# Selective scan: decay in PSUM, two scans of two tiles per state, all of the drive product on GpSimd

## The diff under test

- The decay of the four tiles is written by ScalarE to PSUM banks 0 to 3, one copy only, no longer to two SBUF buffers. VectorE sets the first column of each bank to 0 once ahead of the loop.
- Each state is scanned by two instructions of two tiles (1,024 elements), with semaphores counted per pair of tiles. ScalarE may overwrite a pair's decay once the scan of that pair of the state before is done.
- GpSimd makes all four tiles of the drive product, in two instructions of two tiles; only the first pair of state 0 is made by VectorE.
- The turned state has one buffer (banks 4 and 5) where it had two (banks 0 to 3). The skip term is accumulated straight into the bank that collects the sum (bank 6); `y` is started from bank 7 before the first scan.
- Value products inside the loop all go to bank 7. None is left for after the loop (two were).

```diff
-            for n in range(NS):
-                if n < 2:
-                    pool.wait_ge(a_du, pool_tiles(n))
+            pool.wait_ge(a_du, ET)
+            for n in range(NS):
                 pool.wait_ge(a_B[n // B_CHUNK], 16)
-                need(pool, a_scan, n - 1)
-                tiles = pool_tiles(n)
-                nc.gpsimd.tensor_tensor(drive[:, n % 2, 0:tiles], du[:, 0:tiles, :],
-                                        bc(Brow[:, n, :].unsqueeze(1), [P, tiles, S]), ALU.mult
-                                        ).then_inc(a_drive_pool, 1)
+                for pair in range(PAIRS) if n else [1]:
+                    need(pool, a_scan, (n - 2) * PAIRS + pair + 1)
+                    tiles = slice(2 * pair, 2 * pair + 2)
+                    nc.gpsimd.tensor_tensor(drive[:, n % 2, tiles], du[:, tiles, :],
+                                            bc(Brow[:, n, :].unsqueeze(1), [P, 2, S]), ALU.mult
+                                            ).then_inc(a_drive_pool, 1)
...
+            act.wait_ge(a_restart, 1)
             for n in range(NS):
-                need(act, a_scan, n - 1)
-                for t in range(ET):
-                    e = nc.scalar.activation(decay[:, n % 2, t, 1:], delta[:, t, 1:], ACT.Exp,
-                                             scale=aneg[:, t * NS + n:t * NS + n + 1])
-                e.then_inc(a_decay, 1)
+                for pair in range(PAIRS):
+                    need(act, a_scan, (n - 1) * PAIRS + pair + 1)
+                    for t in (2 * pair, 2 * pair + 1):
+                        e = nc.scalar.activation(bank[t][:, 1:], delta[:, t, 1:], ACT.Exp,
+                                                 scale=aneg[:, t * NS + n:t * NS + n + 1])
+                    e.then_inc(a_decay, 1)
-                if n >= 2:
-                    weigh_state(n - 2)
+                if n:
+                    weigh_state(n - 1)
...
+            nc.vector.memset(psum[:, 0:ET * S].rearrange("p (t s) -> p t s", t=ET)[:, :, 0:1], 0.0).then_inc(a_restart, 1)
...
             for n in range(NS):
-                nc.vector.tensor_tensor_scan(state[:, n % 2].rearrange("p t s -> p (t s)"),
-                                             decay[:, n % 2].rearrange("p t s -> p (t s)"),
-                                             drive[:, n % 2].rearrange("p t s -> p (t s)"),
-                                             0.0, ALU.mult, ALU.add).then_inc(a_scan, 1)
-                if n + 1 < NS:
-                    drive_rest(n + 1)
-                if n == 0:
-                    nc.vector.tensor_copy(y[:, :], bank[7][:, :]).then_inc(a_y, 1)
-                else:
-                    add_state(n - 1)
+                for pair in range(PAIRS):
+                    dve.wait_ge(a_decay, n * PAIRS + pair + 1)
+                    dve.wait_ge(a_drive_pool, n * PAIRS + pair)
+                    tiles = slice(2 * pair, 2 * pair + 2)
+                    nc.vector.tensor_tensor_scan(state[:, n % 2, tiles].rearrange("p t s -> p (t s)"), decay(pair),
+                                                 drive[:, n % 2, tiles].rearrange("p t s -> p (t s)"),
+                                                 0.0, ALU.mult, ALU.add).then_inc(a_scan, 1)
+                    if n and pair == 0:
+                        add_state(n - 1)
...
             for n in range(NS):
-                for j in range(TT):
-                    if n >= 2:
-                        pe.wait_ge(a_y if j else a_ysc, n)
-                    for t in range(ET):
-                        i = nc.tensor.transpose(bank[2 * (n % 2) + j][:, t * P:(t + 1) * P], ...)
-                    i.then_inc(a_turn, 1)
+                for pair in range(PAIRS):
+                    pe.wait_ge(a_scan, n * PAIRS + pair + 1)
+                    for j in range(TT):
+                        if pair == 0:
+                                pe.wait_ge(*((a_y, n + 1) if j else (a_ysc, n)))
+                        for t in (2 * pair, 2 * pair + 1):
+                            i = nc.tensor.transpose(bank[TURNED[j]][:, t * P:(t + 1) * P], ...)
+                    if pair == 0 and n:
+                        sum_state(n - 1)
+                if n + V_EARLY < 2 * NP:
                     half_values(n + V_EARLY)
```

More of the change, by code:

```diff
@@ L33 @@
 CONVOLVED = (0, 1, 3, 2)
-def pool_tiles(n):
-    return 3 if n else 2
+PAIRS = ET // 2
 FFN_ORDER = (1, 0)
@@ L79 @@
 V_EARLY = 3
-V_LATE = 2 * NP - 2
-V_BANKS = (5, 2, 3), (7, 5, 6), (6, 7)
+V_BEFORE = (5, 4)
+TURNED = 4, 5
+Y_SUM, V_BANK = 6, 7
 def value_bank(i):
-    if i < V_EARLY:
-        return V_BANKS[0][i]
-    return V_BANKS[1][(i - V_EARLY) % len(V_BANKS[1])] if i < V_LATE else V_BANKS[2][i - V_LATE]
+    return V_BEFORE[i] if i < len(V_BEFORE) else V_BANK
 VALUE_BEFORE = {i: max((j for j in range(i) if value_bank(j) == value_bank(i)), default=None) for i in range(2 * NP)}
@@ L216, in build @@
     ysc = sb("ysc", [P, 2, DI])
-    decay = sb("decay", [P, 2, ET, S])
     drive = sb("drive", [P, 2, ET, S])
@@ L225, in build @@
     u = sb("u", [P, ET, S])
-    assert sb.at <= middle - (V_EARLY + 1) // 2 * 4 * ST * HW
+    assert sb.at <= middle - value_bytes
     zgate = xn
@@ L283, in build @@
     B_rows = nc.dram_tensor("B_rows", (NS, S), F32, kind="Internal").ap()
-    bank = [nc.alloc_psum_tensor(f"bank{i}", [P, 512], F32) for i in range(8)]
+    psum = nc.alloc_psum_tensor("bank", [P, 8 * 512], F32)
+    bank = [psum[:, i * 512:(i + 1) * 512] for i in range(8)]
+    decay = lambda pair: psum[:, pair * 2 * S:(pair + 1) * 2 * S]
     sem = nc.alloc_semaphore
@@ L293, in build @@
      a_xdps, a_xdbl, a_dt, a_abs, a_relu, a_exp, a_one, a_lost, a_rl, a_ln, a_delta, a_du, a_xdTps, a_xdT, a_relu_act, a_Bout,
-     a_decay, a_drive_pool, a_drive_dve, a_scan, a_turn, a_tap, a_y, a_ysc, a_ysum, a_gated, a_x) = (
+     a_restart, a_decay, a_drive_pool, a_drive_dve, a_scan, a_turn, a_tap, a_y, a_ysc, a_ysum, a_gated, a_x) = (
         sem("a_" + s) for s in
@@ L297, in build @@
          "xdps", "xdbl", "dt", "abs", "relu", "exp", "one", "lost", "rl", "ln", "delta", "du", "xdTps", "xdT", "relu_act",
-         "Bout", "decay", "drive_pool", "drive_dve", "scan", "turn", "tap", "y", "ysc", "ysum", "gated", "x"))
+         "Bout", "restart", "decay", "drive_pool", "drive_dve", "scan", "turn", "tap", "y", "ysc", "ysum", "gated", "x"))
     a_delta_pool = sem("a_delta_pool")
@@ L490, in _ @@
             nc.gpsimd.memset(minus_half[:, :], -0.5).then_inc(zeroed, 1)
-            for s in range(2):
-                nc.gpsimd.memset(decay[:, s, :, 0:1], 0.0).then_inc(zeroed, 1)
             nc.gpsimd.memset(ones_col[:, :], 1.0).then_inc(zeroed, 1)
-            pool.wait_ge(zeroed, 6)
+            pool.wait_ge(zeroed, 4)
             nc.gpsimd.affine_select(out=ident[:, :], in_=ident[:, :], compare_op=ALU.not_equal, fill=1.0, base=0,
@@ L662, in convolved @@
                     nc.scalar.activation(u[:, t, :], u[:, t, :], ACT.Silu).then_inc(a_u, 1)
-            act.wait_ge(zeroed, 6)
+            act.wait_ge(zeroed, 4)
             for i in range(3):
@@ L705, in weigh_state @@
                 act.wait_ge(a_turn, (n + 1) * TT + 1)
-                need(act, a_ysum, n)
-                nc.scalar.activation(ysc[:, (n + 1) % 2, :], bank[2 * (n % 2)][:, :], ACT.Copy,
+                need(act, a_ysum, n - 1)
+                nc.scalar.activation(ysc[:, n % 2, :], bank[TURNED[0]][:, :], ACT.Copy,
                                      scale=xdT[:, 0, DR + NS + n:DR + NS + n + 1]).then_inc(a_ysc, 1)
@@ L712, in value_out @@
                 act.wait_ge(a_vps, i + 1)
[L713 to L717, removed]
                 nc.scalar.activation(raw_values(i // 2)[:, i % 2 * 2 * HW:(i % 2 + 1) * 2 * HW], bank[value_bank(i)][:, :],
@@ L722, in _ @@
             act.wait_ge(a_xdT, 1)
+            act.wait_ge(a_restart, 1)
             for n in range(NS):
-                need(act, a_scan, n - 1)
-                for t in range(ET):
-                    if n == 0:
-                        delta_ready(act, t)
-                    e = nc.scalar.activation(decay[:, n % 2, t, 1:], delta[:, t, 1:], ACT.Exp,
-                                             scale=aneg[:, t * NS + n:t * NS + n + 1])
-                e.then_inc(a_decay, 1)
-                if n == 0:
-                    act.wait_ge(a_turn, 1)
-                    nc.scalar.activation(ysc[:, 0, :], bank[6][:, :], ACT.Copy).then_inc(a_ysc, 1)
-                if n >= 2:
-                    weigh_state(n - 2)
-                for i in range(V_EARLY) if n == 1 else [n - 2 + V_EARLY] if 0 <= n - 2 < V_LATE - V_EARLY else []:
+                for pair in range(PAIRS):
+                    need(act, a_scan, (n - 1) * PAIRS + pair + 1)
+                    for t in (2 * pair, 2 * pair + 1):
+                        if n == 0:
+                            delta_ready(act, t)
+                        e = nc.scalar.activation(bank[t][:, 1:], delta[:, t, 1:], ACT.Exp,
```

(92 more changed lines are left out.)

## The program it belongs to

```python
delta = softplus(dt_proj(x_dbl[:, :16]) + dt_proj_b)      # 512 channels x 512 positions
A = -exp(A_log)                                           # 512 channels x 16 states
def step(state, xs):
    d_t, B_t, C_t, u_t = xs
    dA = exp(d_t[..., None] * A)                          # the decay
    state = state * dA + (d_t * u_t)[..., None] * B_t[:, None, :]     # the drive product is added
    y_t = einsum('be n,bn->be', state, C_t)
y = (y + D * u) * silu(z)
...
v = (encoder_hidden_states @ Wv)                          # value products of the later attention
```

## Baseline

| | before |
|---|---|
| time, median of 3 runs | 509.37 us (508.15 to 509.64) |
| span of the profiled execution, slowest core | 505.4 us |
| VectorE busy over the span | 385.4 us (76%) |
| TensorE matmuls busy | 395.5 us (78%) |
| GpSimd busy | 269.3 us (53%) |
| ScalarE busy | 255.2 us (51%) |
| the 16 scans, busy | 106.9 us, mean 6.682 us |
| share of the scan's line in the chain of work that ended last | 18% |
| first scan starts, last scan starts | 56.24 us, 177.24 us |

### Profiler output for the unedited kernel

One profiled execution on the slowest core, in us unless ns is written; L12 is line 12 of the kernel. 1 busy time (PEld: TensorE's weight loads), 2 busy tenths in 40 slices (PEclk: granted clock), 3 DMA queues, 4 the chain that ended last, 5 costly groups with the idle time before them and its releaser, 6 DMA issues.

```text
span 505.4 us, 6166 instructions; the slowest of 8 cores (496.1 to 505.4 us)
## 1 busy us (share of the span) xinstructions
PE 395.5 (78%) x2236; PEld 326.1 (65%) x2236; DVE 385.4 (76%) x466; ACT 255.2 (51%) x398; POOL 269.3 (53%) x159
## 2 busy tenths in 40 slices
PE   5785457464844489888898898988988979779997
PEld 2235345343532357777787797987987769669996
DVE  2989999999999984645767968878778764954443
ACT  3466435353544424445647657757766665243330
POOL 1747545353535711788656656686786423706540
PEclk9877777889695579999999989999999989968888
DMA  8958000000000006464216262123230003333301
GB/s 214 311 185 224 2 0 0 0 1 0 1 0 0 0 7 181 132 183 166 64 42 170 68 202 67 61 62 84 64 141 27 0 1 126 125 126 125 126 1 42
DMA packets 9103, 42.08 MB, mean 83 GB/s; under 512 B 976, under 2 KB 1104, under 8 KB 7408
## 3 DMA queue, kind: packets, MB, share of 16 engines
q1 hardware_dynamic: 9072, 41.68, 26.7%
HBM read 41.12 MB, written 0.56 MB: 82 GB/s over the span
## 4 chain that ended last, share of the span: by engine, by line
DVE 42%; PE 32%; issue 9%; POOL 7%; ACT 6%; DMA 2%; SPq 1%; DVEq 0%; ACTq 0%; POOLq 0%
DVE state L1058 18%; PE bank L374 11%; PE bank L1687 8%; POOL f_w L518 3%; PE bank L1461 3%; ACT f_w L648 3%; POOL f_raw L512 2%; DMA f_raw<-ffn_w 2%; DVE c_kms L1114 2%; DVE c_max L1186 2%; DVE c_pT L1128 2%; DVE c_kss L1110 2%; PE bank L1497 2%; PE bank L1546 2%; DVE drive L1036 1%
## 5 line engine op out<-in xcount | busy, mean ns | idle before, releaser
L1058 DVE TENSOR_TENSOR_SCAN state<-decay,drive 128x2048 f32<-128x2048 f32 x16 | 106.9, 6682 | 0.1
L556 POOL TENSOR_TENSOR drive<-du,Brow 128x1536 f32<-128x1536 f32 (+1 forms) x16 | 59.0, 3691 | 65.1 <-DVE state L1058 63.3
L1461 PE MATMUL bank<-ident,state 128*128 128x128 f32 x128 | 26.5, 374 | 60.7 <-DVE state L1058 60.7
L1461 PEld LDWEIGHTS bank<-ident,state 128*128 128x128 f32 x128 | 20.8, 191 | 71.3 <-DVE state L1058 71.3
L728 ACT ACTIVATE decay<-delta,aneg 128x511 f32<-128x511 f32 x64 | 41.1, 711 | 46.1 <-DVE state L1058 44.6
L596 POOL TENSOR_TENSOR e_w<-e_raw,e_w 128x2048 fp32r<-128x2048 f32 (+1 forms) x9 | 40.8, 4532 | 36.0 <-ACT e_w L859 36.0
L1687 PEld LDWEIGHTS bank<-e_xT,e_w 128*128 128x128 f32 x384 | 51.3, 211 | 0.9 <-issue 0.2
L1687 PE MATMUL bank<-e_xT,e_w 128*128 128x256 f32 x384 | 51.7, 299 | 0.0
L402 POOL TENSOR_TENSOR c_w<-c_raw,c_w 128x1024 fp32r<-128x1024 f32 (+1 forms) x24 | 48.7, 2031 | 0.0
L591 POOL TENSOR_SCALAR c_p<-c_p,c_rsum 128x512 f32<-128x512 f32 x32 | 22.9, 729 | 31.6 <-DVE c_rsum L1198 31.6
L1497 PE MATMUL bank<-f_xT,f_w 128*128 128x256 f32 x264 | 34.1, 286 | 6.2 <-POOL f_w L518 6.2
(11 more groups left out here) (189 smaller groups left out, 939.0 us busy)
## 6 DMA issues: line engine op xcount, KB each, us to landing
e_raw<-expert_w SPq DMA_DIRECT2D x8, 1536.0 KB, 8.2
f_raw<-ffn_w SPq DMA_DIRECT2D x11, 768.0 KB, 5.0
c_raw<-attn_w SPq DMA_DIRECT2D x16, 512.0 KB, 3.7
Brow<-B_rows SPq DMA_DIRECT2D x4, 1024.0 KB, 9.7
c_raw<-attn_w SPq DMA_DIRECT2D x8, 256.0 KB, 3.2
v_w_first<-value_w SPq DMA_DIRECT2D x1, 1536.0 KB, 17.6
state<-x_gate SPq DMA_DIRECT2D x1, 1024.0 KB, 10.6
ctxT<-ctxT SPq DMA_DIRECT2D x2, 256.0 KB, 3.6
```

The lines of the kernel that those rows point to most:

```text
L556: nc.gpsimd.tensor_tensor(drive[:, n % 2, 0:tiles], du[:, 0:tiles, :], bc(Brow[:, n, :].unsqueeze(1), [P, tiles, S]), ALU.mult).then_inc(a ...
L1058: nc.vector.tensor_tensor_scan(state[:, n % 2].rearrange("p t s -> p (t s)"), decay[:, n % 2].rearrange("p t s -> p (t s)"), drive[:, n % ...
L1461: i = nc.tensor.transpose(bank[2 * (n % 2) + j][:, t * P:(t + 1) * P], state[:, n % 2, t, T + j * P:T + (j + 1) * P], ident[:, :])
```

## Measured

The edit saved 9.7% of the run time.

| | before | after |
|---|---|---|
| time, median | 508.77 us (508.15 to 509.64, 4 runs) | 458.42 us (458.04 to 461.43, 4 runs) |
| ratio to before, 95% interval | | 0.9027 (0.8993 to 0.9062) |
| span of the profiled execution, slowest core | 505.4 us | 459.6 us |
| first scan starts, last scan ends, core 1 | 57.9 us, 183.4 us | 51.9 us, 133.1 us |
| first feed-forward product on TensorE, core 1 | 194.31 us | 143.68 us |

The account below looks back on a forecast made before the run. VectorE was taken to bound the 16 states. Fourteen states saving 2.6 us each give 36 us, plus about 2 us ahead of the loop: 38 us saved, 471 us forecast, range 463 to 481.

Parts of the forecast that it names:

- this mechanism: Scan in the states: reading both inputs from SBUF, it stands still until GpSimd's product ends; reading PSUM, the wait vanishes.
- The time of a state: State loop: VectorE's work 5.2 us, taken as 5.6 us instead of some 8.2; 14 states save 2.6 us each, 36 us.
- The clock of 0.76: TensorE in the states before: busy about 5.5 us a state at this clock, its value products delaying ScalarE when low.
- The start of the states: Ahead of the loop: GpSimd's drive products no longer start amid VectorE's, about 2 us after PSUM zeroing and earlier y copy.
- the exponentials fit behind the other pair's scan: ScalarE in each state: its 2.56 us of exponentials hide while VectorE scans the other pair.
- The strongest way to end slower: States: PSUM scan still blocked by GpSimd's products, about 9.5 us a state, kernel about 525 us; chance of slower 0.04.

## Looking back

### Why the prediction was right in its mechanism and too small in its size

**The main cause, outright.** Before, a scan with decay and drive both in SBUF stood still while a GpSimd product ran: 7.0 us in 14 of 16 states, 4.41 us where GpSimd was idle. With the decay in PSUM a scan takes 2.27 us for half the elements, whatever GpSimd does, and a state takes 5.02 us instead of 8.17 us. With the decay put back into SBUF alone the kernel took 513.54 us against 458.42 us, and a state 8.61 us. With the decay in SBUF and all but three of GpSimd's products left out it took 463.07 us, and a state 5.03 us. Only the two together cost the time. The prediction gave this mechanism and drew it from two facts: the scan ended 4.3 us after GpSimd's product did, and the y instruction, with one operand in PSUM, ran its full speed in the midst of a product. Both readings held.

With the decay in SBUF two scans and two products that would take 9.26 us end to end took 8.61 us, so the two engines take turns but for about 0.33 us of each scan and product, part of which lies in how durations are recorded. The Trainium skill, "SBUF — State Buffer", section "Who interferes with whom", says that an instruction of VectorE with two SBUF inputs contends with a GpSimd instruction that reads SBUF, one with at most one SBUF input does not, and that whichever is issued first keeps the shared ports while the other blocks. The traces agree on each of these but for the 0.33 us. The scan with two SBUF inputs, started after GpSimd's product, took 7.0 us instead of 4.41 us. A GpSimd product of one tile, started after VectorE's, took 1.64 us where the shortest took 1.27 us. The scans with one operand in PSUM took 2.26 to 2.29 us beside GpSimd at work all the time.

**The time of a state was mis-sized.** This is the step that failed: 471 us was forecast, 458.42 us measured, a gain of 50.35 us where 38 were forecast. The prediction summed VectorE's work rightly, two scans of about 2.2 us and 0.74 us for y, 5.2 us. Then it took 5.6 us a state, because TensorE at a low clock would hold up ScalarE. Through ScalarE's value copies the exponentials did come late once, at state 1, by 0.8 us on one core and 1.3 us on another, and there the value products had first waited for `y` to leave their bank. Nothing was lost after it. On a core whose clock was granted at 0.81 in the states, TensorE was busy 17.6 of 20 us, on one granted 1.00 it was busy 15.6 us, and on both VectorE was busy all 20 us and a state took 5.02 us. The hold-up did exist, but stayed inside the slack: on the 0.81 core the first pair of exponentials ended 0.2 us before its scan could start, on the 1.00 core 0.7 us before. The clock of 0.76 that the forecast had from the kernel before was not granted on any core from 62 to 122 us of the profiled execution (0.81 on two cores, 1.00 on six), so what it would have cost here is not shown. VectorE's instructions also follow each other closer than their durations add up: 2.27 + 0.72 + 2.27 is 5.26 us, and the state takes 5.02 us. The 0.58 us between 5.6 and 5.02 is 8.1 us in the 14 states: 44.1 us saved instead of 36.

**The start of the states was mis-sized too.** The prediction gave 2 us for GpSimd's first products no longer running into VectorE's, a term with no row behind it. It measured 4.9 us on each of the eight cores, from the start of VectorE's last three products for du to the start of the first scan: 8.55 us before and 3.66 us after on one core. Those three products fell from 4.06 to 1.88 us together and the first drive product from 4.34 to 1.23 us, 5.3 us in all; the earlier y copy takes 0.6 us of that back, and the zeroing of PSUM took 0.06 us, ahead of this stretch. When this stretch begins differs from one execution and core to the next: it began 2.0 us later to 1.3 us earlier than before, 0.1 us earlier on average. So the first scan starts 2.9 to 6.2 us earlier by core, 5.0 us on average, and 4.9 us is what the change gives on each.

From the start of the first scan to the end of the last each core gained 44.2 to 44.7 us. With the 4.9 us ahead of it that is 49.2 us where 38 were forecast. The two misses, 8 and 2.9 us, make up 11 of the 12 us between forecast and result; the last 1.2 us is not traced to any stage, and the slowest core differs from one execution to the next.

**What the parts of the change were worth.** They are not a sum. With one scan over four tiles instead of two over two the kernel took 495.1 us: the 2.5 us of exponentials then can't hide behind a scan, for PSUM holds one copy, and VectorE idled 2.1 us a state. With the fourth drive tile back on VectorE it took 467.64 us, 9.2 us more, 0.60 us a state. The prediction's claim that the exponentials fit behind the other pair's scan is borne out by the first; the second shows that the tile's 0.66 us was nearly its whole price. With the four tiles scanned two by two but the decay in SBUF, the kernel was no faster than the one before (513.54 us against 509.57 us). The strongest way to end slower, about 525 us with every PSUM scan still blocked, did not come about. With the decay in SBUF, where the scans are blocked as it pictures, a state took 8.61 us and not 9.5.

### What to carry to other kernels

Look at the shortest and the longest of a group before you believe its mean: an instruction that reads 4.4 us in one place and 7.0 us in another, with equal shapes, may be waiting inside itself, as this scan was, and the busy share will not tell. If VectorE reads two operands from SBUF while GpSimd works, put one operand into PSUM when another engine writes it anyway, or leave GpSimd idle at that time. With the decay in PSUM, moving a tile of 0.66 us from VectorE to GpSimd was worth 0.60 us a state; with both operands in SBUF it was not tried by itself. When a buffer falls from two copies to one, split the consumer, so that the producer refills one half while the other is read.

### What the runs showed of the hardware that was not expected

- The exclusion cuts both ways: with the decay in SBUF a product of GpSimd took 4.31 us instead of 2.36 us, and both engines showed as busy throughout while each did little over half of that in work (5.3 and 4.7 us of 8.61 us a state).
- It isn't quite from end to end in the records: about 0.33 us of each scan and product overlap (9.26 us of work in 8.61 us), and instructions of VectorE that follow each other directly overlap by about 0.1 us too.
- A scan costs the same from PSUM and from SBUF: 4.42 and 4.41 us for 2,048 elements per partition, and 2.27 us for 1,024 from either. The Trainium skill, "DVE: opcode table, instruction layouts, handler registers and perf-mode slots", section "Datapath and trigger behaviour", has this scan run at half throughput because its result is fed back. The traces agree: from 1,024 to 2,048 elements the scan grows by 2.15 us, 2.1 ns an element, and VectorE's product grows from 0.66 us for 512 to 1.23 us for 1,024, 1.1 ns an element.
- TensorE's granted clock differed from core to core in the same stretch of the same execution, 0.81 on two cores and 1.00 on six (72 to 112 us), with the same instructions in it.
